# Layer 1 attention regrouped into rounds of two steps, with the output norm on GpSimd

**Profile.** The page is one execution under the profiler, slowest core; times in us unless marked ns, Lnnn a source line. Parts: engine busy times, 40 slices in busy tenths (PEclk is TensorE's granted clock), DMA queues, the critical chain, the costliest instruction groups (busy, mean ns, idle before and its releaser), DMA issues.

```text
span 394.1 us, 8132 instructions
## 1 busy us (share of the span) xinstructions
PE 331.9 (84%) x2511; PEld 251.2 (64%) x2516; DVE 266.9 (68%) x750; ACT 238.6 (61%) x837; POOL 149.1 (38%) x253
## 2 busy tenths in 40 slices
PE   2999899799799838899999999999999998818332
PEld 2487477467468436588888787878788776604022
DVE  2757537846854674356795977879597887665975
ACT  2545946746755743767777676777777675416370
POOL 3032141342323221444554646455563645423013
PEclk9999979978988979789999999999999999966655
DMA  7830000000000010000000000000000000000003
GB/s 204 206 73 0 21 2 1 21 0 0 0 0 0 0 55 0 1 2 2 3 2 0 2 2 2 2 0 3 2 2 2 0 2 3 2 0 0 0 0 107
DMA packets 12483, 7.14 MB, mean 18 GB/s; under 512 B 3808, under 2 KB 12000, under 8 KB 12448
## 3 DMA queue, kind: packets, MB, share of 16 engines
q1 hardware_dynamic: 11728, 6.51, 6.2%
q10 hardware_dynamic: 720, 0.20, 0.2%
HBM read 5.66 MB, written 1.05 MB: 17 GB/s over the span
## 4 chain that ended last, share of the span: by engine, by line
PE 54%; DVE 20%; POOL 9%; issue 9%; ACT 5%; DMA 1%; DVEq 1%; ACTq 0%; POOLq 0%
PE psum L868 11%; PE psum L1162 8%; PE psum L976 7%; PE psum L1176 5%; PE psum L872 4%; POOL work L562 4%; PE psum L874 3%; PE psum L873 3%; DVE work L1381 2%; PE psum L1006 2%; POOL rstd L482 2%; DVE st L1372 2%; ACT work L811 2%; PE psum L1063 2%; DVE hgm L1662 2%
## 5 line engine op out<-in xcount | busy, mean ns | idle before, releaser
L811 ACT ACTIVATE work<-psum,nmx 128x129 f32<-128x129 f32 x256 | 84.3, 383 | 2.1 <-DVE nmx L1528 1.9
L868 PE MATMUL psum<-ident,work 128*128 128x128 f32 (+2 forms) x416 | 70.3, 298 | 14.7 <-DVE work L1381 4.7
L868 PEld LDWEIGHTS psum<-ident,work 128*128 128x128 f32 (+2 forms) x416 | 48.3, 149 | 33.2 <-issue 15.9
L562 POOL TENSOR_TENSOR work<-work,rden 128x512 f32<-128x512 f32 x64 | 66.7, 1042 | 0.0
L785 ACT ACTIVATE work<-psum 128x256 f32<-128x256 f32 x64 | 24.6, 385 | 54.2 <-PE psum L1162 54.2
L872 PE MATMUL psum<-split 128*128 128x256 f32 (+2 forms) x128 | 57.3, 447 | 0.2
L1522 DVE COPY work<-psum 128x512 f32<-128x512 f32 x64 | 43.8, 684 | 9.3 <-PE psum L868 8.4
L811 ACT ACTIVATION_READ_ACCUMULATOR work<-psum,nmx 128x1 f32 x256 | 49.0, 192 | 0.0
L1162 PE MATMUL psum<-work,V 128*64 128x128 f32 x512 | 42.5, 288 | 6.9 <-DVE work L1522 6.8
L976 PE MATMUL psum<-KT,work 64*128 64x129 f32 x512 | 46.4, 300 | 1.5 <-DVE den L1538 0.8
L1528 DVE TENSOR_REDUCE nmx<-psum 128x4 f32<-128x516 f32 x64 | 43.4, 678 | 4.3 <-PE psum L976 3.4
(11 more groups left out here) (183 smaller groups left out, 561.2 us busy)
## 6 DMA issues: line engine op xcount, KB each, us to landing
KT<-in_L_xattn_Wkv SPq DMA_DIRECT2D x2, 384.0 KB, 5.4
X<-in_x SPq DMA_DIRECT2D x1, 768.0 KB, 7.5
out_x<-X SPq DMA_DIRECT2D x3, 256.0 KB, 2.3
work<-in_ctx SPq DMA_DIRECT2D x3, 192.0 KB, 2.5
work<-in_L_xattn_Wq SPq DMA_DIRECT2D x1, 512.0 KB, 7.3
KT<-in_L_xattn_Wout SPq DMA_DIRECT2D x1, 512.0 KB, 5.3
work<-in_L_xattn_Wout SPq DMA_DIRECT2D x1, 512.0 KB, 4.2
X<-in_x SPq DMA_DIRECT2D x1, 256.0 KB, 2.9
```

What stands on the lines that cost most here:

```text
L562: pool.tensor_tensor(sx_[:, :, 0:S], sx_[:, :, 0:S], bcast(rden[n % 2][:, :], S), ALU.mult).then_inc(p_ready.sem, 1)
L811: ins = act.activation(Sx[n % 4][:, j, :], psum[:, here, (j // 2) * K1:(j // 2 + 1) * K1], ACT.Exp, bias=nmx[n % 2][:, j:j + 1], accum_out ...
L868: return pe.transpose(dst, src, ident[0:m, 0:m])
```

**Starting point.**

| quantity | value |
|---|---|
| median of 3 runs | 392.79 us (390.71 to 394.57) |
| the profiled execution's own time | 395.88 us |
| its span | 394.1 us |
| PE busy over the span | 331.9 us (84%) |
| DVE / ACT / POOL busy | 266.9 / 238.6 / 149.1 us |
| 265 to 290 us: PE / DVE / ACT / POOL busy of 25 | 24.07 / 20.43 / 18.04 / 13.25 us, granted clock 1.00 |
| one TensorE step in the timeline, start to start: transposes, query, output, scores, values | 0.39, 0.46, 0.53, 0.65, 0.59 us |
| one group of transposes (4 matmuls), start to end | 0.66 us |
| scaling of the probabilities on POOL, 128x512 | 1042 ns |
| last maxima start / last copy of the output product starts | 336.91 / 345.40 us |

**Reference program.**

```python
def _L1_xattn_ref(x, context, mask, g_norm, null_kv, Wq, Wkv, Wout, g_out):
    x = layer_norm(x, g_norm)                      # 16 batches, 128 x 128
    q = x @ Wq                                     # 16 heads of 64
    k, v = jnp.split(context @ Wkv, 2, axis=-1)
    ...                                            # one null key and value in front: 129 keys
    sim = jnp.einsum('bhid,bhjd->bhij', q, k)      # q and k scaled
    attn = jax.nn.softmax(sim, axis=-1)
    out = jnp.einsum('bhij,bhjd->bhid', attn, v)
    out = out.transpose(0, 2, 1, 3).reshape(b, -1, INNER)
    out = out @ Wout
    return layer_norm(out, g_out)
...
x = x + jnp.tanh(g_xattn[1]) * _L1_xattn_ref(_layernorm(x, axis=-1), ctx_768, ...)
```

**Change tried.** Two steps become a round: both batches of a pair with the same four heads. TensorE's list in a round is: transposes of the first step, two query chunks, output product of the first step, transposes of the second, output product of the second, then values of both, then scores of both. The transposes lag the scores by two rounds and the output products by three. Outputs of both steps are copied by one 128x512 ScalarE operation, and so are two query chunks. The output norm (subtract mean and scale, gain, residual) moves from VectorE to GpSimd. The transposes of the null probabilities become plain matmuls with the identity into the bank of the output product, and the null value product uses 128 rows, zero beyond 16. The diff, cut to its core:

```diff
-        T_LAG, WO_LAG = 3, 4
-        PNT_AT, NULL_AT, Y_AT = 9, 10, 11
-        STATS_AT, AGGR_AT, RSTD_Y_AT, GAIN_AT, X3_AT = 12, 13, 14, 14, 16
-        XSTATS_AT, XAGGR_AT, RSTD_X_AT, XN4_AT, GM_AT = 18, 19, 20, 21, 23
-        LAST = UPT * (NPAIR - 1) + GM_AT
+        RPP = UPT // 2
+        NR = NS // 2
+        T_LAG, WO_LAG = 2, 3
+        PNT_AT, NULL_AT, Y_AT = 5, 6, 6
+        Y_STATS_AT, Y_AGGR_AT, RSTD_Y_AT, X3_AT = 6, 7, 7, 8
+        X_STATS_AT, X_AGGR_AT, RSTD_X_AT, XN4_AT, GM_AT = 9, 10, 10, 11, 12
+        LAST = RPP * (NPAIR - 1) + GM_AT
 
         def unit(n):
-            return 2 * (n // UPT) + n % 2, n % UPT // 2
-
-        def pair_at(n, at):
-
-            t, k = divmod(n - at, UPT)
+            m = n // 2
+            return 2 * (m // RPP) + n % 2, m % RPP
+
+        def pair_at(m, at):
+
+            t, k = divmod(m - at, RPP)
             return t if k == 0 and 0 <= t < NPAIR else None
 
-        def q_chunk(n):
-
-            t, c = (n + UPT - 2) // UPT, (n - 2) % UPT
-            return (t, c) if 1 <= t < NPAIR else None
-
-        def q_count(t, c):
-
-            return c // 2 + 1 if t == 0 else 4 + UPT * (t - 1) + c + 1
-
-        def live(n):
-            return 0 <= n < NS
+        def q_round(m):
+
+            t, hg = (m + RPP - 1) // RPP, (m - 1) % RPP
+            return (t, hg) if 1 <= t < NPAIR else None
+
+        def q_count(t, hg):
+
+            return RPP * t + hg + 1
+
+        def in_rounds(m):
+            return 0 <= m < NR
...
+            def y_affine(t):
+                for bb in range(2):
+                    pool.wait_ge(rstdy_done.sem, rstdy_done.at(t + 1))
+                    ins = pool.tensor_scalar(yS[:, bb, :], yS[:, bb, :], mvy[:, bb, 0:1], rstdy[:, bb:bb + 1],
+                                             ALU.subtract, ALU.mult)
+                ins.then_inc(y_norm.sem, 1)
+
+            def y_gain(t):
+                pool.wait_ge(y_norm.sem, y_norm.at(t + 1))
+                pool.tensor_tensor(yS, yS, gout_bc[:, :].rearrange("p (o d) -> p o d", o=1).to_broadcast([P, 2, D]),
+                                   ALU.mult).then_inc(yg_done.sem, 1)
+
+            def residual(t):
+                pool.wait_ge(yg_done.sem, yg_done.at(t + 1))
+                xp = X[:, 2 * t:2 * t + 2, :]
+                pool.tensor_tensor(xp, xp, yS, ALU.add).then_inc(x3_done.sem, 1)
+
+            pool.memset(pnT, 0.0).then_inc(pnt_zero.sem, 1)
             split_x(1)
-            for n in range(LAST + 1):
-                if live(n - 1):
-                    normalise(n - 1)
-                t = pair_at(n, RSTD_Y_AT)
+            for m in range(LAST + 1):
+                if in_rounds(m - 1):
+                    normalise(2 * (m - 1))
+                    normalise(2 * (m - 1) + 1)
+                t = pair_at(m, RSTD_Y_AT)
                 if t is not None:
                     rstd_y(t)
-                t = pair_at(n, RSTD_X_AT)
+                    y_affine(t)
+                t = pair_at(m, X3_AT)
+                if t is not None:
+                    y_gain(t)
+                    residual(t)
...
             def o_evac(m):
-                act.wait_ge(ot_done.sem, ot_done.at(m + 1))
-                if m >= 2:
-                    act.wait_ge(wo_done.sem, wo_done.at(m - 1))
-                act.activation(oTs[m % 2], bank[5][:, 0:2 * S], ACT.Copy).then_inc(ot_out.sem, 1)
+                act.wait_ge(ot_done.sem, ot_done.at(2 * m + 2))
+                if m >= 1:
+                    act.wait_ge(wo_done.sem, wo_done.at(2 * m))
+                act.activation(oT, bank[5], ACT.Copy).then_inc(ot_out.sem, 1)
...
+            def q_round_evac(t, hg):
+                act.wait_ge(q_done.sem, q_done.at(q_count(t, hg)))
+                act.wait_ge(sim_done.sem, sim_done.at(2 * (RPP * (t - 1) + hg) + 2))
+                act.activation(qT[:, 2 * hg:2 * hg + 2, :], bank[6].rearrange("p (c t) -> p c t", c=2),
+                               ACT.Copy).then_inc(q_out.sem, 1)
...
+            for m in range(LAST + 1):
+                if in_rounds(m - 1):
+                    exponents(2 * (m - 1))
+                if in_rounds(m - 1):
+                    exponents(2 * (m - 1) + 1)
+                t = pair_at(m, PNT_AT)
+                if t is not None:
+                    pn_evac(t)
+                t = pair_at(m, Y_AT)
                 if t is not None:
                     y_evac(t)
-                if live(n - T_LAG):
-                    o_evac(n - T_LAG)
-                t = pair_at(n, PNT_AT)
-                if t is not None:
-                    pn_evac(t)
-                if live(n):
-                    exponents(n)
+                if q_round(m):
+                    q_round_evac(*q_round(m))
+                if in_rounds(m - T_LAG):
+                    o_evac(m - T_LAG)
...
+            def values(n):
+
+                b, hg = unit(n)
+                pe.wait_ge(pt_out.sem, pt_out.at(n + 1))
+                if n >= 2:
+                    pe.wait_ge(ot_out.sem, ot_out.at(n // 2))
                 for j in range(HPU):
                     rows = slice(DH * (j % 2), DH * (j % 2) + DH)
-                    ins = pe.matmul(bank[5][rows, (j // 2) * S:(j // 2 + 1) * S], V[:, b, HPU * hg + j, :],
-                                    PTs[m % 2][:, j * S:(j + 1) * S], start=True, stop=True)
+                    at = (n % 2) * 2 * S + (j // 2) * S
+                    ins = pe.matmul(bank[5][rows, at:at + S], V[:, b, HPU * hg + j, :],
+                                    PTs[n % 2][:, j * S:(j + 1) * S], start=True, stop=True)
                 ins.then_inc(ot_done.sem, 1)
 
-            def out_proj(m):
-                b, hg = unit(m)
-                t, k = divmod(m, UPT)
+            def out_proj(m, h):
+                t, hg = divmod(m, RPP)
                 pe.wait_ge(ot_out.sem, ot_out.at(m + 1))
-                if k == 0:
+                if hg == 0:
                     if t == 0:
                         pe.wait_ge(ld_wo2.sem, ld_wo2.at(16))
                     else:
                         pe.wait_ge(y_out.sem, y_out.at(t))
                 for j in range(2):
-                    ins = pe.matmul(bank[7][:, (b % 2) * D:(b % 2 + 1) * D], oTs[m % 2][:, j * S:(j + 1) * S],
-                                    wo[:, 2 * hg + j, :], start=(k == 0 and j == 0), stop=(k >= UPT - 2 and j == 1),
+                    at = (2 * h + j) * S
+                    ins = pe.matmul(bank[7][:, h * D:(h + 1) * D], oT[:, at:at + S], wo[:, 2 * hg + j, :],
+                                    start=(hg == 0 and h == 0 and j == 0), stop=(hg == RPP - 1 and j == 1),
...
-                    ins = transpose(bank[5][0:NH, (2 + bb) * S:(3 + bb) * S], pnr[t % 2][:, bb, :])
+                    ins = pe.matmul(bank[7][0:NH, (2 + bb) * S:(3 + bb) * S], pnr[t % 2][:, bb, :], ident[:, :],
+                                    start=False, stop=False, skip_group_check=True)
...
+            for m in range(LAST + 1):
+                if in_rounds(m - T_LAG):
+                    p_transposes(2 * (m - T_LAG))
+                if q_round(m):
+                    t, hg = q_round(m)
                     pe.wait_ge(xs_ready.sem, xs_ready.at(t + 1))
-                    pe.wait_ge(q_out.sem, q_out.at(q_count(t, c) - 1))
-                    q_proj(t, c, bank[6][:, 0:2 * S]).then_inc(q_done.sem, 1)
-                if live(n - WO_LAG):
-                    out_proj(n - WO_LAG)
-                t = pair_at(n, NULL_AT)
+                    pe.wait_ge(q_out.sem, q_out.at(q_count(t, hg) - 1))
+                    for c in range(2):
+                        ins = q_proj(t, 2 * hg + c, bank[6][:, c * 2 * S:(c + 1) * 2 * S])
+                    ins.then_inc(q_done.sem, 1)
+                t = pair_at(m, NULL_AT)
                 if t is not None:
                     null_out(t)
-                t = pair_at(n, PNT_AT)
+                if in_rounds(m - WO_LAG):
+                    out_proj(m - WO_LAG, 0)
+                if in_rounds(m - T_LAG):
+                    p_transposes(2 * (m - T_LAG) + 1)
+                if in_rounds(m - WO_LAG):
+                    out_proj(m - WO_LAG, 1)
+                t = pair_at(m, PNT_AT)
                 if t is not None:
                     null_transposes(t)
-                if live(n) and n > 0:
-                    scores(n)
-                if live(n - T_LAG):
-                    t = pair_at(n, NULL_AT)
-                    if t is not None:
-                        pe.wait_ge(pnt_out.sem, pnt_out.at(t + 1))
-                    values(n - T_LAG)
-
+                if in_rounds(m - T_LAG):
+                    for h in range(2):
+                        values(2 * (m - T_LAG) + h)
+                if in_rounds(m):
+                    for h in range(2):
+                        if 2 * m + h > 0:
+                            scores(2 * m + h)
...
-            def y_gain(t, bb):
-                dve.wait_ge(y_aggr.sem, y_aggr.at(2 * t + bb + 1))
```

(159 more changed lines are left out.)

6 lines of the change are left out of this document (removed).

**Outcome.** The kernel now needs 4.3% less time.

The new kernel took 375.81 us (median; 373.67 to 378.98) beside 393.3 us (390.71 to 394.57) for the kernel before: ratio 0.957, 95% interval 0.947 to 0.967. It is faster, by about 17 us, and inside the range that was forecast.

A forecast was written before the change was run, and what follows sets the result against it. TensorE sets the pace, floor 4.8 us a round; with the ring, 5.15 against 5.68, so 32 rounds save 17 us. Less about 2 for tail and 1 to 2 for filling, about -13 from 392.8: 380 us, range 372 to 389.

The forecast's parts named there:

- fewer changes of matmul shape on TensorE: TensorE, between full-array, half-row and half-column matmuls: passing the shape changes once in two steps takes 0.41 us off a round.
- slow VectorE operations: Output norm and residual on VectorE, 916 and 918 ns: most of its wait; four per eight steps are taken away.
- The ring of a round: Serial chain of a round, maxima, copy, transposes, copy, values and scores with handovers of about 0.1 us: 5.0 to 5.1 us.
- TensorE's own floor: TensorE's least time for a round: 2 x 2.62 us for two steps, less 0.41 for shape changes, 4.8 us.
- The filling and the tail: Costs at the ends: filling with two steps per round, 1 to 2 us; GpSimd's norm in the tail, about 2 us.

**Why the prediction was right, and where its reasons were not.**

- **Main cause: fewer changes of matmul shape on TensorE.** The prediction said that the passages between full-array matmuls, scores (half the rows) and values (half the columns) cost TensorE about 0.41 us per two steps and that halving their number gives that back. Right. With nothing altered in the new kernel but the order of the same matmuls, so that a round has six such changes and not three, the kernel took 386.7 us and not 375.8. The body of the attention stage, from the first maxima of the scores to the last (its tail goes from there to the last maximum of the normalised x), took 171.7 us and not 157.7: 14.0 us over 32 rounds, 0.44 us for three changes, and 0.50 us in the middle of the stage. With the output norm on VectorE in both orders it is 11.5 us (171.8 against 160.3). From 165 to 322 us TensorE's matmuls waited only 1.1 us for other engines with six changes a round, against 3.2 us with three, so the order itself costs the time. The Trainium skill, "TensorEngine Tiling (Array Packing)", Key Properties, says that changing the tiling mode drains TensorE; by that rule, the trace agrees: from start to start a group of 16 scores took 1.09 us where two groups of 8 took 1.30.

- **The slow VectorE operations were the wrong suspect.** The prediction put most of TensorE's 5.6 us wait for VectorE on four operations of the output norm, 0.92 us each, and expected a gain from their removal. With them put back on VectorE in the new kernel, the time was 375.1 us, no different. With the move alone made in the old kernel the stage (body and tail) took 194.6 us, as before (194.4), eight steps in its middle 22.86 us against 22.83, and TensorE's matmuls still waited 6.3 us for VectorE's copies, against 6.8. Its times, 389.1 us once and 396.0 to 397.5 in three more executions beside 393.0, show no clear gain either. The four operations did cost 0.92 us each where they stood, but VectorE had the room: it was busy 100.25 of the 125 us from 190 to 315.

- **What did hold VectorE back was one wait at the head of its list.** In the old order the next layer norm of a pair stood ahead of the copy of the transposes and waited for a value from GpSimd (rstdx, the scale of that norm), which was itself queued behind a scaling of 1.04 us: 10.6 us in 6 waits before the tail, and TensorE's matmuls stood 6.8 us in 7 waits for the late copies. With the next norm put one step later in the old kernel, two numbers of the schedule changed, those 6 waits were gone, TensorE's fell to 2.3 us and the body from 180.3 to 175.5 us. In the new kernel the next norm comes a round after its value is ordered and behind the copy, and the wait is gone too. That it is worth as much there is not shown by a run of its own; but without the saving in shapes and with the norm on VectorE the rounds take 22.24 us for eight steps in the middle, and the old order with the next norm later 22.23, so in that pace the rounds bring nothing else. The prediction had the gain from this place, but by another cause.

- **The ring of a round was set too long.** The prediction made the chain maxima, copy, transposes, copy, values, scores 5.0 to 5.1 us and took 5.15 us a round, against 5.68 in the kernel before. It added about 0.1 us for each handover, but in the trace the first copy follows the maxima without a gap (it starts at 256.96 us, and the maxima end at 257.05). A plain round measured 4.83 us, TensorE's own floor as the prediction gave it; with the extra matmuls of the null value the mean of four rounds in the middle is 5.06 us (20.23 for four), and 5.71 us before (22.83). So a round saved 0.65 us and not 0.53, which is 3.8 us over 32 rounds, about what lies between the 380 us that were forecast and 375.8.

- **The filling and the tail were mis-sized, in opposite directions.** The coarser rounds were to cost 1 to 2 us in filling. The trace shows no such cost: the first eight steps took 20.6 us and not 24.2, 1 us less than the pace of the later steps explains (2.6 us for eight steps). By an estimate 2.2 us of the 3.6 are the granted clock, which stood at 0.50 for some 6 us in the trace of the kernel before; the same eight steps at 1.00, with the norm moved, took 22.0 us. Without this piece of luck the same working gives about 1 us of cost in filling, so the forecast of 1 to 2 us is neither shown nor refuted. The norm on GpSimd was to cost 2 us behind the last scores. The tail grew by 3.6 us, from 14.1 to 17.7; 2.6 of them are the norm, since with it back on VectorE the tail was 15.1. GpSimd's four passes took 0.79 us twice and 0.72 us twice, above the 0.35 to 0.7 that were estimated. From the statistics of y to those of x it is 5.10 us, against 2.72:

```profile
326.85 0.49 DVE L1588 BATCH_NORM_STATS2 sty<-work 128x6 f32<-128x128 f32 x2 [2.98 <-ACT work L826]
...
328.73 1.58 POOL L587 TENSOR_SCALAR work<-work,mvy,rstdy 128x128 f32<-128x128 f32 x2
330.40 0.72 POOL L593 TENSOR_TENSOR work<-work,gout_bc 128x256 f32<-128x256 f32 x1
331.20 0.72 POOL L599 TENSOR_TENSOR X<-X,work 128x256 f32<-128x256 f32 x1
331.95 0.48 DVE L1600 BATCH_NORM_STATS2 stx<-X 128x6 f32<-128x128 f32 x2 [3.44 <-POOL X L599]
```

- **The sum.** The stage went from 194.4 to 175.4 us. Body: -14.0 shapes, -4.8 the wait for rstdx, -3.8 for what remains, which lies in the first eight steps and is in part the clock, in part open; tail: +3.6. The split depends a little on the order in which the parts are taken: with the norm still on VectorE the shapes are worth 11.5 us and the move of the norm 2.6 us of the body. The move of the norm contributes nothing to the whole: 2.6 us less in the body, 2.6 more in the tail.

**What to carry to other kernels.**

Where small matmuls of different shapes alternate and TensorE is the engine that sets the pace, group those of one shape, even across independent pieces of work, and price each passage by the idle time ahead of the weight loads. Before an engine's slow operations are moved away, look in the table of waits for what the engine itself stands for: an operation off the critical path that waits at the head of an in-order list delays all that is behind it, and one step of distance cured it here. Moving work to an idle engine can come back in the tail, where nothing hides it. And compare the pace in the middle of a stage as well as its whole length: it separates what a change does in every step from what happens once at the start.

**What the runs showed of the hardware.**

The same VectorE operation with two tensor inputs, 128 x 128 float32, took 918 ns in the kernel before, where it ran beside GpSimd's scaling of the probabilities (from 249.06 us, the scaling from 248.79), and 342 ns with the norm back on VectorE in the new kernel, where it started just ahead of that scaling. The next norm, an operation with one tensor input, took 341 ns in the kernel before (median), and 1067 ns at most in the new kernel with the norm back on VectorE, where it fell behind the start of a scaling. The Trainium skill, "SBUF — State Buffer", Terms, says that VectorE and GpSimd hold a common port pair one at a time, for a whole instruction. The runs agree: that next norm of 1.07 us ended at 230.94 us, GpSimd's scaling at 230.86 (229.71 + 1.15). The delay falls on whichever operation is placed there, not on a particular one; that scaling, with a VectorE operation started ahead of it, took 1.15 us and not 1.04.

A change of shape between groups of matmuls cost about 0.15 us here (0.44 us for three), more than two and a half times the distance from one score matmul to the next, 0.055 us (8 more in 0.44 us).
